# A matrix stream in loads of 16 blocks and two slots, in place of 4 blocks and eight slots

### What does this kernel compute?

```python
# x, u: (8192, 64) f32; adj: (8192, 8192) f32
keep = (u >= 0.1).astype(x.dtype)
x_drop = x * keep / (1.0 - 0.1)
s = x + jnp.matmul(adj, x_drop)
out = (s - mean(s, -1)) / sqrt(var(s, -1) + 1e-5)
```

### Which lines change?

The looped sections' loads hold 16 blocks (8 MiB, 64 KB a partition) and go to a ring of two slots; a section is 4 loads instead of 16. The eighth section keeps its load sizes. Its loads go to 13 places of 12 KB a partition: three of their own behind the ring, and five cut out of each slot, each free once the last load of that slot has been used. `start_z` comes after a section's last matmul of the matrix, where it stood ahead of the last load's matmuls.

```diff
-TB = 4
+TB = 16
 TILES = ROWS // TB
-SLOTS = 8
+SLOTS = 2
+SLOT = TB * CHUNK
 LOOPED = CHUNKS - 1
+MAIN = LOOPED * TILES
+WIDE_TB = 4
+WIDE_TILES = ROWS // WIDE_TB
+PLACE = WIDE_TB * 2 * WIDE
+OWN = 3
+CUT = SLOT // PLACE
+PLACES = ([SLOTS * SLOT + i * PLACE for i in range(OWN)] + [i * PLACE for i in range(CUT)]
+          + [SLOT + i * PLACE for i in range(CUT)])
...
-        adj_ring = sb("adj_ring", [P, SLOTS, TB * CHUNK])
+        adj_ring = sb("adj_ring", [P, SLOTS * SLOT + OWN * PLACE])
...
                     sp.wait_ge(tile_used, (r - 1) * SLOTS + s + 1)
-                    sp.dma_start(adj_ring[:, s], adj_tiles[r * SLOTS + s]).then_inc(adj_loaded[s], 16)
+                    sp.dma_start(adj_ring[:, s * SLOT:(s + 1) * SLOT],
+                                 adj_tiles[r * SLOTS + s]).then_inc(adj_loaded[s], 16)
+            def place_free(n):
+                if n >= len(PLACES):
+                    sp.wait_ge(tile_used, MAIN + n - len(PLACES) + 1)
+                elif n >= OWN + CUT:
+                    sp.wait_ge(tile_used, MAIN)
+                elif n >= OWN:
+                    sp.wait_ge(tile_used, MAIN - 1)
+            n = 0
+            for t in range(WIDE_TILES):
+                at = PLACES[n % len(PLACES)]
+                place_free(n)
+                sp.dma_start(adj_ring[:, at:at + PLACE], adj_wide[t]).then_inc(last_loaded[n % len(PLACES)], 16)
                 n += 1
...
                     pe.wait_ge(adj_loaded[t % SLOTS], (g * (TILES // SLOTS) + t // SLOTS + 1) * 16)
-                    if t == TILES - 1:
-                        start_z(pe, g, g * CB, HALF)
-                    multiply(pe, t % SLOTS, TB, t * TB, HALF)
+                    multiply(pe, t % SLOTS * SLOT, TB, t * TB, HALF)
+                start_z(pe, g, g * CB, HALF)
                 turn_back(pe, g, HALF)
```

More of the change, by code:

```diff
@@ L28 @@
 CB = CHUNK // P
-TB = 4
+TB = 16
 TILES = ROWS // TB
-SLOTS = 8
+SLOTS = 2
+SLOT = TB * CHUNK
 LOOPED = CHUNKS - 1
-ROUNDS = LOOPED * TILES // SLOTS
+MAIN = LOOPED * TILES
+ROUNDS = MAIN // SLOTS
 NARROW = P
 WIDE = HALF - NARROW
+WIDE_TB = 4
+WIDE_TILES = ROWS // WIDE_TB
 NARROW_LOADS = [8, 8, 8, 8, 8, 8, 4, 4, 4, 2, 2]
+PLACE = WIDE_TB * 2 * WIDE
[3 more added lines that the diff above has]
+          + [SLOT + i * PLACE for i in range(CUT)])
 XPARTS = 4
@@ L81, in build @@
         adj_loaded = [sem(f"adj_loaded{i}") for i in range(SLOTS)]
+        last_loaded = [sem(f"last_loaded{i}") for i in range(len(PLACES))]
         tile_used = sem("tile_used")
@@ L108, in _ @@
             for s in range(SLOTS):
-                sp.dma_start(adj_ring[:, s], adj_tiles[s]).then_inc(adj_loaded[s], 16)
+                sp.dma_start(adj_ring[:, s * SLOT:(s + 1) * SLOT], adj_tiles[s]).then_inc(adj_loaded[s], 16)
             with sp.Fori(1, ROUNDS) as r:
@@ L121, in _ @@
             for blocks in NARROW_LOADS:
-                sp.wait_ge(tile_used, n - SLOTS + 1)
+                at = PLACES[n % len(PLACES)]
+                place_free(n)
                 size = blocks * 2 * NARROW
-                sp.dma_start(adj_ring[:, n % SLOTS, 0:size],
+                sp.dma_start(adj_ring[:, at:at + size],
                              adj_narrow[first * P:first * P + P * size].rearrange("(p c) -> p c", p=P)
-                             ).then_inc(adj_loaded[n % SLOTS], 16)
+                             ).then_inc(last_loaded[n % len(PLACES)], 16)
                 first += size
@@ L135, in _, with multiply @@
                                     base=0, pattern=[[-1, P]], channel_multiplier=1).then_inc(ident_ready, 1)
-        def multiply(pe, slot, blocks, first, width):
+        def multiply(pe, at, blocks, first, width):
             for b in range(blocks):
                 for h in range(2):
-                    col = (b * 2 + h) * width
+                    col = at + (b * 2 + h) * width
                     last = nc.tensor.matmul(acc[h * D:(h + 1) * D, 0:width], xd[:, first + b, :],
-                                            adj_ring[:, slot, col:col + width],
+                                            adj_ring[:, col:col + width],
                                             start=(first + b == 0), stop=(first + b == ROWS - 1))
@@ L168, in _ @@
                     pe.wait_ge(adj_loaded[t % SLOTS], (g * (TILES // SLOTS) + t // SLOTS + 1) * 16)
-                    if t == TILES - 1:
-                        start_z(pe, g, g * CB, HALF)
-                    multiply(pe, t % SLOTS, TB, t * TB, HALF)
+                    multiply(pe, t % SLOTS * SLOT, TB, t * TB, HALF)
+                start_z(pe, g, g * CB, HALF)
                 turn_back(pe, g, HALF)
[L173 to L178, removed]
+            n = 0
+            for t in range(WIDE_TILES):
+                pe.wait_ge(last_loaded[n % len(PLACES)], (n // len(PLACES) + 1) * 16)
+                multiply(pe, PLACES[n % len(PLACES)], WIDE_TB, t * WIDE_TB, WIDE)
                 n += 1
+            start_z(pe, LOOPED, LOOPED * CB, WIDE)
             turn_back(pe, LOOPED, WIDE)
@@ L184, in _ @@
                     start_z(pe, LOOPED + 1, ROWS - 2 * NARROW // P, NARROW)
-                pe.wait_ge(adj_loaded[n % SLOTS], (n // SLOTS + 1) * 16)
-                multiply(pe, n % SLOTS, blocks, first, NARROW)
+                pe.wait_ge(last_loaded[n % len(PLACES)], (n // len(PLACES) + 1) * 16)
+                multiply(pe, PLACES[n % len(PLACES)], blocks, first, NARROW)
                 first += blocks
@@ L212, in _ @@
                 act_section(act, g, (g + 1) * TILES, g * CB, HALF)
-            act_section(act, LOOPED, CHUNKS * TILES, LOOPED * CB, WIDE)
-            act_section(act, LOOPED + 1, CHUNKS * TILES + len(NARROW_LOADS), ROWS - 2 * NARROW // P, NARROW)
+            act_section(act, LOOPED, MAIN + WIDE_TILES, LOOPED * CB, WIDE)
+            act_section(act, LOOPED + 1, MAIN + WIDE_TILES + len(NARROW_LOADS), ROWS - 2 * NARROW // P, NARROW)
         def dve_section(dve, section, width):
@@ L271, in loads @@
         return np.ascontiguousarray(np.swapaxes(a, -5, -4))
-    adj_tiles = loads(looped, TB).reshape(LOOPED * TILES, P, TB * CHUNK)
-    adj_wide = loads(last[:, :, :, :wide], TB).reshape(TILES, P, TB * 2 * WIDE)
+    adj_tiles = loads(looped, TB).reshape(MAIN, P, SLOT)
+    adj_wide = loads(last[:, :, :, :wide], WIDE_TB).reshape(WIDE_TILES, P, PLACE)
     pieces, first = [], 0
```

### What did one profiled run look like?

The page is one execution under the profiler, slowest core; times in us unless marked ns, Lnnn a source line. Parts: engine busy times, 40 slices in busy tenths (PEclk is TensorE's granted clock), DMA queues, the critical chain, the costliest instruction groups (busy, mean ns, idle before and its releaser), DMA issues.

```text
span 653.2 us, 5501 instructions
## 1 busy us (share of the span) xinstructions
PE 487.2 (75%) x2386; PEld 161.2 (25%) x2386; DVE 30.2 (5%) x43; ACT 30.5 (5%) x41; POOL 0.7 (0%) x6
## 2 busy tenths in 40 slices
PE   0867777776787777777787677877778777787786
PEld 0212222222221222222232222222123122232255
DVE  5500000000000000000000000000000000000000
ACT  0000001000020001000010000100001000010000
POOL 0000000000000000000000000000000000000000
PEclk9999999999999999999999999999999999999999
DMA  8999999999999999999999999999999999999995
GB/s 339 429 427 426 430 425 430 428 428 429 427 428 428 428 428 428 430 426 429 428 427 430 427 429 427 429 430 427 429 428 427 431 427 428 425 428 425 426 420 227
DMA packets 22471, 274.84 MB, mean 421 GB/s; under 512 B 2496, under 2 KB 2752, under 8 KB 5312
## 3 DMA queue, kind: packets, MB, share of 16 engines
q1 hardware_dynamic: 21168, 272.64, 98.4%
q10 hardware_dynamic: 1296, 2.10, 0.8%
HBM read 272.63 MB, written 2.10 MB: 421 GB/s over the span
## 4 chain that ended last, share of the span: by engine, by line
DMA 86%; PE 11%; SPq 1%; issue 1%; ACT 0%; DVE 0%; ACTq 0%
DMA adj_ring<-adj_tiles 77%; PE acc L142 9%; DMA adj_ring<-adj_wide 8%; DMA adj_ring<-adj_narrow 2%; PE z L150 1%; SPq L109 1%; SPq L106 0%; SPq L107 0%; PE z L157 0%; SPq L114 0%; ACT aggT L195 0%; ACT std L199 0%; DVE sq_sum L219 0%; DVE y L223 0%; ACT sq L197 0%
## 5 line engine op out<-in xcount | busy, mean ns | idle before, releaser
L142 PE MATMUL acc<-adj_ring,xd 128*64 128x512 f32 (+2 forms) x2304 | 469.7, 553 | 145.6 <-DMA adj_ring<-adj_tiles 133.8
L142 PEld LDWEIGHTS acc<-adj_ring,xd 128*64 128x64 f32 x2304 | 150.7, 137 | 457.4 <-issue 219.8
L219 DVE TENSOR_REDUCE sq_sum<-sq 128x8 f32<-128x512 f32 (+2 forms) x9 | 5.6, 627 | 605.4 <-ACT sq L197 605.4
L195 ACT COPY aggT<-acc 128x512 f32<-128x512 f32 (+2 forms) x9 | 4.8, 539 | 541.5 <-PE acc L142 541.5
L150 PE MATMUL z<-xc,ident 128*128 (+2 forms) x18 | 9.2, 595 | 11.1 <-DMA adj_ring<-adj_tiles 10.2
L157 PE MATMUL z<-centre,aggT 128*128 128x128 f32 x64 | 9.5, 289 | 5.8 <-ACT aggT L195 5.8
L195 ACT ACT_TABLE_LOAD x7 | 9.0, 1283 | 67.2 <-DMA out<-y 66.2
L157 PEld LDWEIGHTS z<-centre,aggT 128*128 128x128 f32 x64 | 7.8, 191 | 12.9 <-ACT aggT L195 12.9
L199 ACT ACT_TABLE_LOAD x7 | 9.0, 1283 | 0.1
L150 PEld LDWEIGHTS z<-xc,ident 128*128 128x128 f32 x18 | 2.7, 188 | 18.0 <-issue 16.5
L223 DVE TENSOR_TENSOR y<-z,rstd 128x512 f32<-128x512 f32 (+2 forms) x9 | 5.7, 632 | 0.3
(11 more groups left out here) (5 smaller groups left out, 0.5 us busy)
## 6 DMA issues: line engine op xcount, KB each, us to landing
adj_ring<-adj_tiles SPq DMA_DIRECT2D x112, 2048.0 KB, 35.3
adj_ring<-adj_wide SPq DMA_DIRECT2D x16, 1536.0 KB, 26.8
adj_ring<-adj_narrow SPq DMA_DIRECT2D x6, 1024.0 KB, 22.4
xd<-u SPq DMA_DIRECT2D x4, 512.0 KB, 7.2
xc<-x SPq DMA_DIRECT2D x4, 512.0 KB, 7.9
out<-y ACTq DMA_DIRECT2D x7, 256.0 KB, 9.4
adj_ring<-adj_narrow SPq DMA_DIRECT2D x3, 512.0 KB, 14.2
adj_ring<-adj_narrow SPq DMA_DIRECT2D x2, 256.0 KB, 10.4
```

The source lines that it names most:

```text
L142: last = nc.tensor.matmul(acc[h * D:(h + 1) * D, 0:width], xd[:, first + b, :], adj_ring[:, slot, col:col + width], start=(first + b == 0) ...
L195: nc.scalar.copy(aggT[:, 0:width], acc[:, 0:width]).then_inc(acc_copied, 1)
L219: nc.vector.tensor_reduce(sq_sum[:, 0:cb], sq[:, 0:cb], AX.X, ALU.add).then_inc(sq_summed, 1)
```

### How fast was the old version?

| what | value |
|---|---|
| time, median | 655.07 us |
| profiled execution, span | 653.2 us |
| TensorE matmul busy | 487.2 us (75%) |
| VectorE, ScalarE busy | 30.2 and 30.5 us |
| granted TensorE clock | 1.000 |
| moved | 274.84 MB, mean 421 GB/s |
| loads of the looped sections | 112, 2048.0 KB each, median 35.3 us from issue to landing |
| smallest store of `out` (64.0 KB) | 1.6 us from issue to landing |

### What did the forecast say?

The prediction took the adjacency matrix transfers as the bound. Denser 8 MiB loads (19.42 instead of 19.60 us) save about 5 us over 28 loads, with the queue fed and tail unchanged: 650.5 us, range 646 to 657.

### Faster or slower?

The kernel now needs 1.2% more time.

The changed kernel takes 663.13 us (median of 4 runs, 662.45 to 664.04) against 655.1 us: ratio 1.0125, 95% interval 1.0113 to 1.0136. In the profile the last large load is used from 575.46 us, where the chain of before has it landed at 567.4. That is 8.0 us later, as the whole span is (661.2 against 653.2 us), so all of the difference arises in the looped sections; from that landing to the end it is 85.8 us in both.

The account below looks back on a forecast made before the run.

Parts of the forecast that it names:

- bound by the transfers of the matrix: Looped sections: DMA moves 428 GB/s while TensorE idles; 2 MiB take 4.90 us, of which matmuls fill 3.65 us.
- 8 MiB in one load streams denser: Large loads: 8 MiB in one load takes 19.42 instead of 19.60 us, from a fixed 0.06 us per load.
- the density: Gain from larger loads in the looped sections: about 5 us over 28 loads.
- a large load is used up in about 14 us: Looped sections: 64 matmul records, scaled from 32 in 7.09 us; next load issued some 5.6 us before the running one ends.
- the queue stays fed: Two-slot ring: 5.6 us of lead was expected to suffice, also at a section's end.
- a small store lands 1.6 us after its issue: Measure set against the 5.6 us lead, to claim that the load queue does not run dry.
- The other side: Strongest slower case: 64 KB rows no denser, 16 engines drift apart, about 0.3 us idle per load, about 663 us; slower 0.18.
- the tail stays as it is: After the last large load: TensorE ends near 625, just ahead of the last wide landing at 627; narrow part unchanged.

### Why was the prediction wrong?

The main cause: with two slots, a load has to be issued several us before the running one lands, and TensorE released the slot too late for that because its clock fell in the wait before most loads. With the clock kept up by matmuls that nothing reads, the same loads in the same two slots took 650.59 us instead of 663.13, and the time in which the DMA engines stood still between loads went from 6.4 us to 0.02 us in the profiled runs.

- That the loop is bound by the transfers of the matrix, and that 8 MiB in one load streams denser: right. With only a quarter of each load multiplied, so that the slot was free early, the kernel took 648.79 us, and loads without a store between them landed 19.36 us apart, where 19.42 was forecast and four loads of 2 MiB took about 19.6 us. The gain was there for the taking: about 5 us was forecast for the density, and the run with matmuls that nothing reads is 4.5 us below the kernel before.
- That a large load is used up in about 14 us, and the next one therefore issued some 5.6 us before the running one ends: this is the step that failed. The 14 us were scaled from matmuls that ran at the full clock, and no reason was given why the clock would stay there. The kernel before waits about 1.2 us for each load of 2 MiB and keeps a granted clock of 1.00; with large loads the same idle share comes in one wait of 2.7 us and more. After the change the trace shows the clock at 0.50 at the end of such a wait, and the matmuls took 15.3 to 17.0 us in 23 of the 28 large loads. The next load was issued only 2.5 to 4.5 us ahead in 17 of 26 cases.
- That the queue stays fed, since a small store lands 1.6 us after its issue: wrong as a measure for this, and without this second slip the shorter lead would have counted as enough. That store of 64 KB is the last transfer of the kernel; the large loads queue behind each other, and the 16 engines end their parts of one up to 3.0 us apart, so the first of them run out well before the landing. Loads issued 2.5 to 2.8 us ahead landed 19.8 to 22.1 us after the one before; of 11 issued about 4.5 us or more ahead all but one took 19.3 to 19.9 us. With the unread matmuls still in place and the slot released behind six of them, 2.6 us or more later, the kernel took 674.31 us.
- The account: the density gives back about 4.5 us (655.05 to 650.59) and the late release costs 12.5 us (650.59 to 663.13), over 26 waits for a slot 0.48 us each; together the 8 us that were measured. Of the late release's cost, engines standing still are 6.4 us of the profiled run. Most of the rest is rows that took longer to move: a row of 64 KB took 2.46 us in the mean, against 2.42 us in the run with unread matmuls, and over 208 rows an engine that makes some 8 us; about half of it fell within 8 us of the seven issues that came latest. Together that is about the 14.4 us by which the looped sections took longer than in that run's profile.
- The other side, as forecast: rows no denser, engines drifting apart, 0.3 us idle per load and 663 us. The time was met, and so was the size of the idling (6.4 us over 26 waits, 0.25 us each), but not the reason. The rows are denser, and two loads in the queue alone bring no idling: the run with unread matmuls has 0.02 us of it and the run with a quarter of the matmuls none.
- That the tail stays as it is: right for this kernel. From the landing of the last large load to the end of the span it is 85.8 us in both traces (567.4 to 653.2 and 575.4 to 661.2). In the run with unread matmuls it is 87.2 us (560.9 to 648.1), so of the 6.5 us by which the looped sections ended earlier there, 1.4 us did not reach the end; why was not tested.

Loads of 8 blocks in four slots, with the same bytes in the ring, took 650.9 us: a larger load alone was not the fault, it took the two slots and the late release together. The Trainium skill, page TensorE: Matmul & The Clock Gate, section HAM oscillation — how this bites in real kernels, describes loops in which the wait for the next transfer throttles TensorE afresh for each tile; the trace agrees for most loads (0.50 after an idle stretch of 2.82 us; in one case 1.00 after 3.66 us). The page books the loss to TensorE's own work, whereas here TensorE was not the bound and the loss came through the slot that it released late.

Open: why some rows take longer, and how much of the 674.31 us with the release moved back comes from unread matmuls in TensorE's way, or from their absence after the turn back, were not taken apart.

### What carries over to other kernels?

When loads are made larger and slots fewer, compute the lead of the next issue as load time minus the time of use, hold it against the time at which the first DMA engine ends its part and not against the landing, and take the time of use at the clock that the engine will have after the longer wait, not at the one that short waits allowed. Keep one more load in the queue than two slots give: four slots of half the size had most of the gain of denser rows (650.9 against 655.1 us) and none of the loss. An engine that is idle a quarter of the time can still set the end by when it frees a buffer.

### What did the runs show of the hardware beyond that?

- The busy share did not tell the clock: TensorE was busy 75% of the span before and 77% after, with clocks of 1.000 and 0.912. What differed is how the idle time was cut: waits of about 1.2 us before, of 2.7 us and more ahead of most loads after. A longer wait did not always do it: after one of 3.66 us the clock was still 1.00.
- Two matmuls that write the two halves of the accumulator's partitions run side by side: ten filler matmuls took 4.46 us when they alternated between the halves and 8.32 us when all wrote one half.
- When the queue was fed in time, the stream reached 433 GB/s with rows of 64 KB, 431 with 32 KB and 429 with 16 KB, over the same 480 us of each run. The Trainium skill, page DMA: Bandwidth & Descriptors, section Where 436 GB/s comes from, puts the ceiling of the 16 SBUF ports at 435.2 GB/s; the 433 of the run with a quarter of the matmuls lies just under it.
- In the changed kernel, whose queue ran dry, the engines stood still for 6.4 us in all, and single rows of 64 KB took up to 4.1 us; in the run with a quarter of the matmuls, whose queue never did, none took over 2.44 us.
